# Cross-attention with a mixture of experts: the last expert by batches, a sum on GpSimd, and reordered loads, norm and ranking

### What is the reference?

```python
    def _L0_xattn_ref(k, v, q, Wk, Wv, bv, Wq, bq, Wo, bo):
        kp = jnp.einsum('bsd,ed->bse', k, Wk)
        vp = jnp.einsum('bsd,ed->bse', v, Wv) + bv
        qp = jnp.einsum('bsd,ed->bse', q, Wq) + bq
        scale = 1.0 / jnp.sqrt(jnp.float32(kp.shape[-1]))
        scores = jnp.einsum('bqd,bkd->bqk', qp, kp) * scale
        probs = jax.nn.softmax(scores, axis=-1)
        ctx = jnp.einsum('bqk,bkd->bqd', probs, vp)
        return jnp.einsum('bqd,ed->bqe', ctx, Wo) + bo

    def _L0_ffn_ref(x, router_w, router_b, w1, w3, w2):
        E, K = (4, 2)
...
        logits = xf @ router_w + router_b
        probs = jax.nn.softmax(logits, axis=-1)
        top_p, top_i = jax.lax.top_k(probs, K)
        top_p = top_p / jnp.sum(top_p, axis=-1, keepdims=True)
        gates = jnp.zeros((T, e), xf.dtype).at[jnp.arange(T)[:, None], top_i].add(top_p)
        h = jax.nn.silu(jnp.einsum('td,edf->etf', xf, w1)) * jnp.einsum('td,edf->etf', xf, w3)
        expert_out = jnp.einsum('etf,efd->etd', h, w2)
        out = jnp.einsum('te,etd->td', gates, expert_out)
...
    x = x + _L0_xattn_ref(ctx_1024, ctx_1024, _layernorm(x, axis=-1), ...)
    x = x + _L0_ffn_ref(_layernorm(x, axis=-1), ...)
```

### What does the change do?

- Start: `wq` and `wk` are loaded by the sync queue, behind the first tile of x; `bq` alone stays on ScalarE's queue. The bias product is one of its own (`q_bias`), later. Three more warming products follow `qk_w`. GpSimd starts to split the context only when the first norm is done. TensorE transposes context groups 2 and 3 of batch 0 behind score(0, 0) instead of ahead of it, and VectorE makes the remainder of group 1 ahead of that of q.
- Middle: on VectorE, the norm of batch 2 comes behind the shift of the logits and ahead of the ranking. The ranking of the second half is spread over units 11, 12 and 13 instead of all at unit 8, its exponential goes from unit 11 to 13, its gates from 13 to 16, and units 13 and 14 instead of 11 and 12 have their remainder on VectorE.
- End: units 28 to 31 hold, instead of one slice of F for 512 tokens, two slices for 256 tokens: 28 and 29 batch 2, 30 and 31 batch 3. The output products of units 28 and 29 come behind the `a` and `b` of unit 31. The gated output of batch 2 is added by GpSimd, and that of batch 3 by VectorE.

The diff, without the semaphores' bookkeeping:

```diff
@@ -39,17 +39,19 @@
     UNITS = HALVES * E * FC
+    LAST = UNITS - FC
     BANK = 512
...
     SHIFT = BANK - REST
-    LOW_ON_DVE = (11, 12, 30, 31)
+    LOW_ON_DVE = (13, 14, 30, 31)
     EARLY_PIECES = 6
...
     WARM = 8
+    KEEP_WARM = 3
     EPS = 1e-5
...
@@ -210,7 +215,7 @@
 
-        slots = [("qk_w",), ("xn1T", 0), ("ctxT", 0, 0), ("q", 0)] + [("ctxT", 0, g) for g in range(1, NG)]
+        slots = [("qk_w",), ("xn1T", 0), ("ctxT", 0, 0), ("q_bias",), ("q", 0)] + [("ctxT", 0, g) for g in range(1, NG)]
 
@@ -232,7 +237,7 @@
         late = {2: [("logits", 2), ("attn", 3)], 3: [("gates", 0)], 5: [("xn2T", 3)], 7: [("logits", 3)],
-                15: [("gates", 1)], 20: [("outT", 0), ("outT", 1)], UNITS: [("outT", 2), ("outT", 3)]}
+                17: [("gates", 1)], 20: [("outT", 0), ("outT", 1)], UNITS: [("outT", 2), ("outT", 3)]}
         for u in sorted(late):
@@ -273,6 +278,11 @@
             return range(each * (b - 1), each * b)
+
+        def last_part(n, h):
+
+            m = BPH * (n - LAST) + h
+            return m // FC, m % FC
 
@@ -299,6 +309,8 @@
             sp.dma_start(xs[:, 0], xv[:, 0]).then_inc(x0_loaded, 16)
+            sp.dma_start(wq_sb[:, :], wq).then_inc(wqk_loaded, 16)
+            sp.dma_start(wk_sb[:, :], wk).then_inc(wqk_loaded, 16)
             load_ctx(0)
@@ -408,6 +420,7 @@
             nc.gpsimd.memset(euler[:, :], 2.718281828459045).then_inc(pool_step, 1)
+            pool.wait_ge(xn1_ready, NJ)
             context_high(0)
@@ -438,10 +451,14 @@
                     rstd_of(1, var2_ready, rstd2_ready, B)
-                if n == 11:
+                if n == 13:
                     gate_exp(1)
...
                     low(n)
+
+            k, c = HALVES * E - 1, BATCH_COLUMNS[0]
+            pool.wait_ge(y_taken, takings(k, 0))
+            nc.gpsimd.tensor_tensor(moeT[:, c], moeT[:, c], gated[:, k % 2, c], ALU.add).then_inc(moe_early, 1)
 
...
@@ -512,20 +531,18 @@
 
-            act.dma_start(bq_sb[:, :], bq.rearrange("(p o) -> p o", o=1)).then_inc(wqk_loaded, 16)
-            act.dma_start(wq_sb[:, :], wq).then_inc(wqk_loaded, 16)
-            act.dma_start(wk_sb[:, :], wk).then_inc(wqk_loaded, 16)
             nc.scalar.preload_act_table(ACT.Exp)
+            act.dma_start(bq_sb[:, :], bq.rearrange("(p o) -> p o", o=1)).then_inc(bq_loaded, 16)
             take(("qk_w",))
-            qk = bank(("qk_w",))
-            nc.scalar.activation(q_bias[:, :], qk[:, D:D + 1], ACT.Copy, scale=SCALE)
-            nc.scalar.activation(qk_w[:, :], qk[:, 0:D], ACT.Copy, scale=SCALE).then_inc(act_took, 1)
+            nc.scalar.activation(qk_w[:, :], bank(("qk_w",))[:, 0:D], ACT.Copy, scale=SCALE).then_inc(act_took, 1)
             def take_weights(s, dst):
...
             take_ctxT(0, 0)
+            take(("q_bias",))
+            nc.scalar.activation(q_bias[:, :], bank(("q_bias",))[:, 0:1], ACT.Copy, scale=SCALE).then_inc(act_took, 1)
             take_q(0)
...
@@ -744,17 +760,25 @@
 
-            def rank_experts(half):
-
-                lg = logits[:, half * TPH:(half + 1) * TPH, :]
-                as_j = lg.rearrange("p t (o j) -> p t o j", o=1).broadcast_to([P, TPH, E, E])
-                as_e = lg.rearrange("p t (e o) -> p t e o", o=1).broadcast_to([P, TPH, E, E])
+            def half_logits(half):
+                return logits[:, half * TPH:(half + 1) * TPH, :]
+
+            def shift_logits(half):
+                lg = half_logits(half)
                 then(nc.vector.tensor_reduce(top[:, :], lg, AXX, ALU.max))
...
                                         ALU.subtract).then_inc(shift_ready, 1)
+
+            def compare_logits(half):
+                lg = half_logits(half)
+                as_j = lg.rearrange("p t (o j) -> p t o j", o=1).broadcast_to([P, TPH, E, E])
+                as_e = lg.rearrange("p t (e o) -> p t e o", o=1).broadcast_to([P, TPH, E, E])
                 nc.vector.tensor_tensor(greater[:, :, :, :], as_j, as_e, ALU.is_gt)
                 then(nc.vector.tensor_tensor(equal[:, :, :, :], as_j, as_e, ALU.is_equal))
+
+            def rank_experts(half):
+
                 then(nc.vector.tensor_tensor(equal[:, :, :, :], equal[:, :, :, :],
@@ -778,9 +802,10 @@
             ctxT_low(0, 0)
+            ctxT_low(0, 1)
             q_low(0)
-            for g in range(1, NG):
-                ctxT_low(0, g)
+            ctxT_low(0, 2)
+            ctxT_low(0, 3)
 
@@ -844,14 +869,17 @@
                 for i, c in enumerate(BATCH_COLUMNS):
-                    src = acc[(k + 1) % 2][:, c]
-                    if k == HALVES * E - 1:
-                        dve.wait_ge(y_done, UNITS + i)
-                        src = last_y[i]
-                    nc.vector.tensor_tensor(dst[:, c], src, gate_rows[:, half, e, c], ALU.mult).then_inc(y_taken, 1)
+                    nc.vector.tensor_tensor(dst[:, c], acc[(k + 1) % 2][:, c], gate_rows[:, half, e, c],
+                                            ALU.mult).then_inc(y_taken, 1)
                 for i, c in enumerate(BATCH_COLUMNS):
...
                     nc.vector.tensor_tensor(moeT[:, c], moeT[:, c], dst[:, c], ALU.add).then_inc(moe_ready, 1)
+
+            def gate_last(i):
+                k, c = HALVES * E - 1, BATCH_COLUMNS[i]
+                dve.wait_ge(y_done, UNITS - FC + FC // BPH * (i + 1))
+                nc.vector.tensor_tensor(gated[:, k % 2, c], last_y[i], gate_rows[:, HALVES - 1, E - 1, c],
+                                        ALU.mult).then_inc(y_taken, 1)
 
@@ -879,8 +907,10 @@
             take_logits(1)
+            shift_logits(0)
+            ln2(B - 2)
+            compare_logits(0)
             rank_experts(0)
-            ln2(B - 2)
             xn2T_low(B - 2)
@@ -898,8 +928,13 @@
                     take_logits(3)
+                if n == 11:
+                    shift_logits(1)
+                if n == 12:
+                    compare_logits(1)
+                if n == 13:
                     rank_experts(1)
-                if n == 13:
+                if n == 16:
                     make_gates(1)
@@ -922,7 +957,11 @@
                                         ALU.subtract).then_inc(hl_dve, 1)
-            combine(HALVES * E - 1)
+            gate_last(0)
+            gate_last(1)
+            k, c = HALVES * E - 1, BATCH_COLUMNS[1]
+            dve.wait_ge(y_taken, takings(k, 1))
+            nc.vector.tensor_tensor(moeT[:, c], moeT[:, c], gated[:, k % 2, c], ALU.add).then_inc(moe_ready, 1)
             finish(2)
...
@@ -1071,7 +1112,10 @@
                 open_slot(s)
-                pe.wait_ge(moe_ready, b + 1)
+                if b == B - BPH:
+                    pe.wait_ge(moe_early, 1)
+                else:
+                    pe.wait_ge(moe_ready, b + (1 if b < B - BPH else 0))
                 for j in range(NJ):
@@ -1091,21 +1135,33 @@
 
-            pe.wait_ge(wqk_loaded, 48)
-            qk = bank(("qk_w",))
-            nc.tensor.matmul(qk[:, 0:D], wq_sb[:, :], wk_sb[:, :], start=True, stop=True)
-            nc.tensor.matmul(qk[:, D:D + 1], wk_sb[:, :], bq_sb[:, :], start=True, stop=True).then_inc(filled, 1)
+            pe.wait_ge(wqk_loaded, 32)
+            nc.tensor.matmul(bank(("qk_w",))[:, 0:D], wq_sb[:, :], wk_sb[:, :], start=True, stop=True).then_inc(filled, 1)
+            for _ in range(KEEP_WARM):
+                nc.tensor.matmul(scores[:, 0:P], probs[:, 0, 0:P], probs[:, 0, 0:P], start=True, stop=True)
             pe.wait_ge(consts_ready, 1)
...
             fill_ctxT(0, 0)
+            pe.wait_ge(bq_loaded, 16)
+            open_slot(("q_bias",))
+            nc.tensor.matmul(bank(("q_bias",))[:, 0:1], wk_sb[:, :], bq_sb[:, :], start=True, stop=True).then_inc(filled, 1)
             fill_q(0)
-            for g in range(1, NG):
-                fill_ctxT(0, g)
+            fill_ctxT(0, 1)
 
...
                 nc.tensor.transpose(bank(("woT",))[:, 0:D], wo_sb[:, :], ident[:, :]).then_inc(filled, 1)
+
+            def last_product(dst, which, n):
+
+                for h, cols in enumerate(BATCH_COLUMNS):
+                    i, c = last_part(n, h)
+                    f = slice(c * P, (c + 1) * P)
+                    tok = slice((BPH * (HALVES - 1) + i) * S, (BPH * (HALVES - 1) + i + 1) * S)
+                    ins = matmul3(dst[:, cols], w_hi[:, E - 1, which, f], w_lo[:, E - 1, which, f],
+                                  xn2T_hi[:, tok], xn2T_lo[:, tok])
+                return ins
 
@@ -1122,7 +1178,11 @@
                     pe.wait_ge(exped, 2 * NT - 1)
-                matmul3(a_ps[n % 2], w_hi[:, e, 0, f], w_lo[:, e, 0, f], xn2T_hi[:, tok], xn2T_lo[:, tok]).then_inc(a_done, 1)
+                if n < LAST:
+                    ins = matmul3(a_ps[n % 2], w_hi[:, e, 0, f], w_lo[:, e, 0, f], xn2T_hi[:, tok], xn2T_lo[:, tok])
+                else:
+                    ins = last_product(a_ps[n % 2], 0, n)
+                ins.then_inc(a_done, 1)
 
...
@@ -1150,23 +1214,22 @@
 
-                k, ch = n // FC, n % FC
```

(64 more changed lines are left out.)

### Where does the old version spend its time?

The page is one execution under the profiler, slowest core; times in us unless marked ns, Lnnn a source line. Parts: engine busy times, 40 slices in busy tenths (PEclk is TensorE's granted clock), DMA queues, the critical chain, the costliest instruction groups (busy, mean ns, idle before and its releaser), DMA issues.

```text
span 152.8 us, 2386 instructions
## 1 busy us (share of the span) xinstructions
PE 142.4 (93%) x789; PEld 120.5 (79%) x789; DVE 99.3 (65%) x225; ACT 89.7 (59%) x183; POOL 78.7 (52%) x72
## 2 busy tenths in 40 slices
PE   7897889999999999999979999989999999999981
PEld 7776768899999989998958887856868888787861
DVE  2458978767787585833968555977663946263773
ACT  3163698788578855788224777463565365665540
POOL 2830147036927580964783556339276566556700
PEclk9999999999999999999999999999999999999999
DMA  5989800003100400050000371000007002000002
GB/s 130 363 206 386 256 0 4 0 0 93 53 0 0 132 9 0 0 137 4 0 0 0 122 270 28 2 0 0 0 4 275 0 0 73 0 0 0 0 0 69
DMA packets 7509, 10.00 MB, mean 65 GB/s; under 512 B 1189, under 2 KB 5066, under 8 KB 7242
## 3 DMA queue, kind: packets, MB, share of 16 engines
q1 hardware_dynamic: 7066, 9.73, 19.2%
q10 hardware_dynamic: 432, 0.13, 0.4%
HBM read 9.31 MB, written 0.54 MB: 65 GB/s over the span
## 4 chain that ended last, share of the span: by engine, by line
PE 71%; DVE 13%; issue 7%; ACT 4%; POOL 4%; POOLq 0%; DVEq 0%; ACTq 0%
PE scores L950 8%; PE scores L952 8%; PE scores L951 8%; PE acc L950 6%; PE acc L952 6%; PE acc L951 6%; PE transit L986 5%; PE acc L1033 4%; PE scores L1006 3%; PE scores L1011 3%; PE scores L1007 3%; DVE row_max L663 2%; PE transit L977 2%; DVE xn L646 2%; POOL probsT_lo L430 2%
## 5 line engine op out<-in xcount | busy, mean ns | idle before, releaser
L430 POOL TENSOR_TENSOR probsT_lo<-probs,probsT_hi 128x512 fp32r<-128x512 f32 x19 | 24.1, 1269 | 19.8 <-ACT probsT_hi L589 19.8
L950 PE MATMUL scores<-xn2T_hi,w_hi 128*128 128x512 f32 x64 | 26.2, 410 | 0.0
L951 PE MATMUL scores<-xn2T_lo,w_hi 128*128 128x512 f32 x64 | 25.3, 395 | 0.0
L952 PE MATMUL scores<-xn2T_hi,w_lo 128*128 128x512 f32 x64 | 25.3, 395 | 0.0
L868 DVE TENSOR_TENSOR probs<-scores,probs 128x512 f32<-128x512 f32 x20 | 13.8, 689 | 16.1 <-ACT probs L583 10.3
L589 ACT ACTIVATE probsT_hi<-probs 128x512 fp32r<-128x512 f32 x20 | 12.7, 634 | 19.6 <-DVE probs L868 19.6
L583 ACT ACTIVATE probs<-scores 128x512 f32<-128x512 f32 x31 | 18.1, 587 | 1.4 <-PE scores L952 1.4
L348 POOL TENSOR_TENSOR rstd<-var_eps,neg_half 128x2 f32<-128x2 f32 x8 | 5.7, 711 | 22.7 <-DVE var_eps L641 22.6
L430 POOL TENSOR_TENSOR probsT_lo<-ctx_sb,probsT_hi 128x512 fp32r<-128x512 f32 x9 | 11.7, 1297 | 10.7 <-ACT probsT_hi L589 10.7
L663 DVE TENSOR_REDUCE row_max<-scores 128x1 f32<-128x1024 f32 (+1 forms) x16 | 15.6, 987 | 2.0 <-PE scores L1011 1.6
L487 ACT ACTIVATE probs<-scores,neg_max 128x1024 f32<-128x1024 f32 (+1 forms) x16 | 14.8, 929 | 1.8 <-DVE neg_max L667 1.8
(11 more groups left out here) (168 smaller groups left out, 345.3 us busy)
## 6 DMA issues: line engine op xcount, KB each, us to landing
w_raw<-in_L_ffn_w_dram SPq DMA_DIRECT2D x12, 256.0 KB, 3.0
ctx_sb<-gates_scratch SPq DMA_DIRECT2D x2, 1024.0 KB, 4.4
ctx_sb<-in_ctx_dram SPq DMA_DIRECT2D x6, 256.0 KB, 3.3
ctx_sb<-in_ctx_dram SPq DMA_DIRECT2D x3, 512.0 KB, 6.3
out_dram<-x_sb SPq DMA_DIRECT2D x4, 128.0 KB, 1.9
x_sb<-in_x_dram SPq DMA_DIRECT2D x1, 384.0 KB, 5.3
ctx_sb<-in_ctx_dram SPq DMA_DIRECT2D x4, 32.5 KB
x_sb<-in_x_dram SPq DMA_DIRECT2D x1, 128.0 KB, 2.5
```

The source lines that it names most:

```text
L430: nc.gpsimd.tensor_tensor(h_lo[:, n % 3, :], h_f[n % 3], h_hi[:, n % 3, :].bitcast(F32), ALU.subtract).then_inc(hl_done, 1)
L950: nc.tensor.matmul(dst, lhs_hi, rhs_hi, start=first, stop=False)
L951: nc.tensor.matmul(dst, lhs_hi, rhs_lo, start=False, stop=False)
L952: return nc.tensor.matmul(dst, lhs_lo, rhs_hi, start=False, stop=last)
```

### What were the times without the change?

| | before |
|---|---|
| median of 3 runs | 154.56 us (154.27 to 155.04) |
| profiled execution | 154.55 us, span 152.8 us |
| TensorE (PE) busy | 142.4 us, 93% of the span |
| VectorE (DVE) busy | 99.3 us, 65% |
| ScalarE (ACT) busy | 89.7 us, 59% |
| GpSimd (POOL) busy | 78.7 us, 52% |
| granted TensorE clock | full in all 40 slices |

### Faster or slower?

The edit cost 0.88% of the run time.

| | before | after |
|---|---|---|
| median, 7 runs of each | 154.48 us (154.27 to 155.04) | 155.60 us (155.14 to 156.00) |
| ratio | | 1.0088, 95% interval 1.0055 to 1.0121 |
| span of the profiled execution | 152.8 us | 153.8 us |
| TensorE busy | 142.4 us | 142.4 us |
| VectorE busy | 99.3 us | 97.2 us |

The kernel became slower by 1.1 us, where 0.9 us less was forecast. The times of the kernel before lie in two clusters, 152.7 to 153.5 and 154.2 to 155.6 us. Its seven here and its traced execution are all of the upper one, while the runs of before beside the experiments held both. So the ratios of the experiments only support what the traces show, and against an execution of the lower cluster the loss would be more than 1.1 us.

A forecast was written before the change was run, and what follows sets the result against it. VectorE was taken to pace the kernel until about 18 us, then TensorE, with a serial tail at the close. The terms +1.0 - 1.0 - 0.6 - 0.3 gave -0.9 us, so 153.7 us, within 152.5 to 154.8.

The forecast's parts named there:

- terms of the middle: Middle: batch 2's norm ahead of the ranking, 1.0 us saved; waits for the split around the second ranking, 0.6 us saved.
- Start, charged 1.0 us: Start: first row maximum comes at about 13.6 us instead of 12.46, behind later transposes and remainders; 1.0 us lost.
- so 1.0 us goes: Middle: TensorE's 1.1 us wait for batch 2's norm goes, as the norm fits behind the value products; 1.0 us saved.
- a wait of busy TensorE comes off the end: From about 18 us: TensorE is busy nearly all the time, so a wait removed there shortens the kernel.
- strongest rival: Start and middle: late first maximum costs 1.4 us, VectorE's exponential wait returns nearly all the middle's gain; about 155.4 us.
- 0.6 us of them as saved: Middle: of three split waits, 0.7 and 0.3 us in sum, around the second ranking and its exponential, 0.6 us saved.
- End, 0.3 us: End: batch 2's product and sum leave the last chain of 0.76 and 0.34 us; 0.3 us saved.

### Why was the prediction wrong?

The kernel was forecast 0.9 us faster (153.7 us) and was 1.1 us slower (155.6 against 154.5 us). The forecast added +1.0 us for the start, -1.0 for the norm of batch 2, -0.6 for the second ranking and -0.3 for the end. Laid side by side, the traces of the two kernels give +0.63, -0.27, +1.01 and -0.29 us. Two terms of the middle failed, one in size and one in sign.

**The main cause** of the loss is made of two reorderings. TensorE transposes context groups 2 and 3 of batch 0 behind score(0, 0), which holds VectorE's first row maximum back by 1.5 to 1.8 us; with that alone undone the changed kernel took 154.48 us, level with runs of before from both clusters of its times (ratio 0.9993). And the remainders of units 13 and 14 are on VectorE, next to a gated sum; with the second half's schedule (ranking, remainders, exponential, gates) undone TensorE loses 0.01 instead of 1.01 us between units 8 and 16. With both undone the kernel took 152.85 us, 0.57% less than before. Most of that gain is the faster pace of the early products: the kernel before with three more warming products, and nothing else changed, took 153.37 us beside it.

**Start, charged 1.0 us: right in mechanism, near in size partly by luck (0.63 us).** The chain from q's remainder to the row maximum took 2.7 us (10.37 to 13.09), forecast 2.4. But q's remainder ended at 10.37 instead of the forecast 11.2 us, because TensorE ran the early products at full pace sooner; four transposes took 0.66 us where before they took 1.06. The sum had no term for this pace, and it hid most of what the order costs: against the kernel before with three more warming products, which has full pace early too, the changed kernel is not 0.6 but 2.5 us late at score(1, 0). The shorter normalisations (0.60 us instead of 1.44, forecast 0.5 less) were a matter of the execution and not of GpSimd's new wait: the kernel before with only more warming, without that wait, also has them at 0.60 us.

**Norm of batch 2, "so 1.0 us goes": this step failed.** It rested on the premise that a wait of busy TensorE comes off the end. The wait went and brought TensorE 1.2 us at the output product of unit 0, but 0.27 us of it were left at that of unit 8, and the norm alone, on the kernel before, gave a ratio of 0.9991 and nothing kept. Product 2 (the h of unit 2) stands on VectorE behind the gates, and those behind GpSimd's exponential of 2.9 us. In the units that follow, a ring of VectorE's product and ScalarE's rounded part of h, rounded part of the next weights and silu takes 2.4 us (products at 86.44, 88.84 and 91.23 us in the changed kernel) against TensorE's 2.1 us a unit. TensorE runs into it ahead of unit 6, at the remainder of batch 3's normalised tile. In the kernel before, then in the changed one:

```profile
92.07 0.42 DVE L735 TENSOR_TENSOR xn2T_lo<-transit,xn2T_hi 128x256 fp32r<-128x256 f32 x1
...
92.64 0.24 PE L950 MATMUL transit<-rw_hi,xn2T_hi 128*128 128x4 f32 x1
```

```profile
92.44 0.42 DVE L751 TENSOR_TENSOR xn2T_lo<-transit,xn2T_hi 128x256 fp32r<-128x256 f32 x1
...
93.00 0.24 PE L991 MATMUL transit<-rw_hi,xn2T_hi 128*128 128x4 f32 x1 [0.61 <-DVE xn2T_lo L751]
```

The prediction named this giving back as its strongest rival and put that outcome at 155.4 us. That the measured 155.6 us lies so near is luck in part: the rival had the norm's gain given back, which came true, but also a start of 1.4 us, where the traces show 0.63, and no loss at the second ranking, where they show 1.0.

**Second ranking, "0.6 us of them as saved": this step failed, with the wrong sign, +1.0 us.** The sum looked at where the ranking went, and not at what the moved remainders would lie beside. Changed kernel, VectorE:

```profile
110.86 0.69 DVE L896 TENSOR_TENSOR probs<-scores,probs 128x512 f32<-128x512 f32 x1
112.25 0.69 DVE L901 TENSOR_TENSOR probsT_lo<-probs,probsT_hi 128x512 fp32r<-128x512 f32 x1 [0.70 <-ACT probsT_hi L606]
112.86 0.68 DVE L865 TENSOR_TENSOR probs<-acc,ctx_sb 128x512 f32<-128x512 f32 x1
113.57 0.69 DVE L868 TENSOR_TENSOR probsT<-probsT,probs 128x512 f32<-128x512 f32 x1
114.30 0.69 DVE L896 TENSOR_TENSOR ctx_sb<-scores,probs 128x512 f32<-128x512 f32 x1
```

Product 15 starts 3.4 us behind product 14, its remainder on GpSimd is done at 117.0 us, and TensorE waits 1.04 us for it. The exponential, which moved too, is not what delays that remainder: GpSimd had idled 3.98 us ahead of it, for ScalarE's rounded part. Before, the two remainders lay in units 11 and 12, and the gated sum stood alone:

```profile
104.74 0.69 DVE L868 TENSOR_TENSOR probs<-scores,probs 128x512 f32<-128x512 f32 x1
106.13 0.69 DVE L873 TENSOR_TENSOR probsT_lo<-probs,probsT_hi 128x512 fp32r<-128x512 f32 x1 [0.70 <-ACT probsT_hi L589]
106.74 0.69 DVE L868 TENSOR_TENSOR ctx_sb<-scores,probs 128x512 f32<-128x512 f32 x1
108.12 0.69 DVE L873 TENSOR_TENSOR probsT_lo<-ctx_sb,probsT_hi 128x512 fp32r<-128x512 f32 x1 [0.70 <-ACT probsT_hi L589]
108.73 0.68 DVE L868 TENSOR_TENSOR probs<-scores,probs 128x512 f32<-128x512 f32 x1
```

There products followed one another in 2.0 us. With the ranking in one block at unit 8 again and the remainders left at 13 and 14 the loss was the same 1.01 us. The spread ranking did save what was forecast of it at first, 0.7 us at unit 9, but TensorE lost that again at unit 15. With the remainders at 12 and 13 the loss was 0.38 us.

**End, 0.3 us: right.** TensorE's lag behind the kernel before falls from 1.34 us at unit 27 to 1.05 us at the last addition, and by 0.24 to 0.29 us in every trace with the new end; in the two of the kernel before with one thing changed it does not fall.

### What carries over to other kernels?

A wait that TensorE loses is worth only what the slowest elementwise chain behind it also gains: follow the next few units on VectorE, ScalarE and GpSimd, and compare their period with TensorE's, before crediting it. An operation that waits for another engine in the middle (product, 0.70 us for ScalarE, remainder) should be placed in a unit where that engine has nothing else, as the wait can't be filled in a fixed order. When work of TensorE is moved behind something, look for what another engine makes of it and has ahead of its next long operation: here the transposes of two groups, 0.7 us of TensorE's time, moved behind a score, delayed a row maximum by 1.5 to 1.8 us. And when a change also makes the early products run at full pace, measure that part alone on the old kernel first: here three more warming products alone were worth 0.8 us of the old kernel's median, and such a gain hid part of what the order costs.

### What did the runs show of the hardware?

With eight warming products TensorE worked at half pace from 1.04 us on, idled 0.6 us from 4.82 us, and stayed at nearly half pace until about 10.3 us. With eleven and no gap it reached full pace at about 4.5 us, and of the two clusters of times of the kernel before (152.7 to 153.5 and 154.2 to 155.6 us) the higher was gone. The first clock that the two traces record is the full level, 2.4 GHz, from 10.2 us on with eight and from 4.5 us on with eleven; ahead of it nothing is recorded, and the 1.00 shown for these slices in the profile is no reading. There the durations tell the level: the same four transposes took 1.06 and 0.60 us. The seven traces with the changed start, without a gap, have the full level from 4.2 to 6.9 us on, the two with a gap from 10.2 and 10.6. No execution of the lower cluster of before was traced, so that the clusters are the early and the late rise of the clock is argued and not shown. The Trainium skill, page TensorE: Matmul & The Clock Gate, section What's actually happening, says that the array's clock is halved by default until activity releases it, and that the same kernel can see different numbers of slow products from run to run; the seven traces agree.

A ranking operation of 128x64 elements took 0.22 us alone and 1.20 to 1.33 us when both its inputs were in SBUF and GpSimd had begun a remainder: it ended with GpSimd's (77.52 against 77.43 us in the run with the norm alone). The Trainium skill, page SBUF — State Buffer, sections Who interferes with whom and Summary: rules for kernel authors, says that a VectorE instruction with two SBUF inputs contends with a GpSimd instruction that reads SBUF, and that the second one to issue blocks fully until the first finishes; the trace agrees. Products that read PSUM kept 0.69 us beside GpSimd (116.17 us in the changed kernel, beside GpSimd's 115.73 to 117.00), and so did the context's remainder, which reads PSUM too (8.07 us, beside 6.96 to 9.33).
